# Projections finished in their own step, turned tiles in free projection banks, transposes ahead of the values

## What was changed

VectorE finishes a projection (its low part, or the output added to y) in the step that makes it, behind the row maxima, and no more at the start of the next. In a hole the two turned tiles go to the two projection banks. Before a bank is written, TensorE waits for whoever used it last. In a full step the transposes stand ahead of the values. The first batch's second norm (bias, statistics, root, scaling) moves from the last group to the one before it, its load one group earlier, and a small exponential stands behind the self attention's last root.

```diff
--- before.py
+++ after.py
@@ -150,11 +150,11 @@
         self.softmax = [sc.sb(n, [P, 2, T]) for n in ("negmax", "den", "rden")]
 
 
-def add_bo(nc, held, u, c):
+def add_bo(nc, held, u, c, tiles=None):
 
     x2, T = held.x2[:, u, :, :], held.norm2.T
     nc.gpsimd.wait_ge(held.y_loaded[u], 16 * c + 16)
-    for i in range(T):
+    for i in range(T) if tiles is None else tiles:
         nc.gpsimd.tensor_tensor(x2[:, i, :], x2[:, i, :], held.bo[:, :], ALU.add).then_inc(held.norm2.summed, 1)
 
 
@@ -197,7 +197,7 @@
     strip = sc.sb("strip", [P, (2 * T - 1) * P])
     ones = sc.sb("ones", [P, P], F32R)
     negmax, den, rden = sc.sb("negmax", [P, T]), sc.sb("den", [P, T]), sc.sb("rden", [P, T])
-    norm = Norm(sc, T, D)
+    norm, unused = Norm(sc, T, D), sc.sb("unused", [P, 1])
     wraw, craw = sc.sb("wraw", [P, NWP, D]), sc.sb("craw", [P, K, S])
 
 
@@ -429,7 +429,12 @@
             x1_hi_tile(b, 0)
             x1_hi_tile(b, 1)
 
+    def scalar_exp_table():
+        act.wait_ge(norm.have_std, NB)
+        act.activation(unused[:, :], norm.std[:, 0:1], ACT.Exp, scale=0.0)
+
     me.scalar_begin, me.scalar_batch, me.x1_hi_tile = scalar_begin, scalar_batch, x1_hi_tile
+    me.scalar_exp_table = scalar_exp_table
 
 
 
@@ -770,9 +775,25 @@
 
         return step >= 0 and SCHEDULE[g][step] is None
 
-    def item_before(g, step):
-
-        return SCHEDULE[g][step - 1] if step else SCHEDULE[g - 1][-1] if g else PROLOGUE[-1]
+
+
+    BANK = {item: ("proj", n % 2) for n, item in enumerate(ORDER)}
+    users = list(PROLOGUE)
+    for g, steps in enumerate(SCHEDULE):
+        for step, item in enumerate(steps):
+            pair = [("T", g, 2 * step), ("T", g, 2 * step + 1)]
+            if item:
+                users.append(item)
+                BANK.update({tile: ("turned", e) for e, tile in enumerate(pair)})
+            else:
+                made_so_far = sum(user[0] != "T" for user in users)
+                BANK.update({tile: ("proj", (made_so_far + e) % 2) for e, tile in enumerate(pair)})
+            users += pair
+    users += EPILOGUE
+    BEFORE, latest = {}, {}
+    for user in users:
+        BEFORE[user] = latest.get(BANK[user])
+        latest[BANK[user]] = user
 
     def head_done(g, step):
 
@@ -805,9 +826,10 @@
     k_doubled = [[sc.sem(f"k_doubled{e}{r}") for r in range(2)] for e in range(2)]
     wv_loaded, c_loaded, x_loaded, bias_ready = held.wv_loaded, held.c_loaded, held.x_loaded, held.bias_ready
 
-    def bank_of(item):
-
-        return projp[:, NUMBER[item] % 2, :]
+    def bank_of(user):
+
+        kind, n = BANK[user]
+        return (projp if kind == "proj" else tpsum)[:, n, :]
 
     def sides(e):
 
@@ -909,7 +931,7 @@
                 double_k(g + 1, j)
                 sp.wait_ge(proj_mm, made("Q", g + 1, j))
                 load_pair(wq, wqparts, nh * PAIRS + j + 1, wq_loaded)
-        if g == GROUPS - 2:
+        if g == GROUPS - 3:
             load_x2(0)
         if opens:
             sp.wait_ge(wo_loaded, 16 * K * (h + 1))
@@ -961,9 +983,10 @@
                 split_out(g - 1, PAIRS - 1)
             for j in (LAST_OUT_AT if last else OUT_AT).get(step, []):
                 split_out(g, j)
-            if last and step == 2:
-                pool.wait_ge(held.bo_loaded, 16)
-                add_bo(nc, held, 0, 0)
+            if g == GROUPS - 2 and step < T:
+                if step == 0:
+                    pool.wait_ge(held.bo_loaded, 16)
+                add_bo(nc, held, 0, 0, [step])
 
     def gpsimd_all():
         for t in range(LEAD):
@@ -1010,7 +1033,7 @@
         wait(act, av_mm, TILES * g + t + 1 - LAG)
         if g == t == 0:
             act.wait_ge(before.y_stored, 16 * NB)
-        nc.scalar.copy(pt[:, t % LAG, HI, :], tpsum[:, t % 2, :]).then_inc(pt_hi, 1)
+        nc.scalar.copy(pt[:, t % LAG, HI, :], bank_of(("T", g, t))).then_inc(pt_hi, 1)
 
     def o_first(g, n):
 
@@ -1047,7 +1070,7 @@
                     o_first(*head)
                 pt_hi_tile(g, 2 * step)
                 pt_hi_tile(g, 2 * step + 1)
-            if last and step == 6:
+            if g == GROUPS - 2 and step == 8:
                 held.norm2.root(nc, 0)
             if last and step >= STEPS - 2:
                 ws_hi_part(step - STEPS + 2)
@@ -1057,6 +1080,7 @@
         act.wait_ge(before.lower, (T - 1) * NB)
         proj_hi_part(PROLOGUE[0])
         before.norm.root(nc, NB - 1)
+        before.scalar_exp_table()
         for item in PROLOGUE[1:4]:
             proj_hi_part(item)
         before.x1_hi_tile(NB - 1, 0)
@@ -1130,7 +1154,7 @@
 
     def pt_lo_tile(g, t):
         dve.wait_ge(pt_hi, TILES * g + t + 1)
-        nc.vector.tensor_tensor(pt[:, t % LAG, LO, :], tpsum[:, t % 2, :], as_f32(pt[:, t % LAG, HI, :]),
+        nc.vector.tensor_tensor(pt[:, t % LAG, LO, :], bank_of(("T", g, t)), as_f32(pt[:, t % LAG, HI, :]),
                                 ALU.subtract).then_inc(pt_lo, 1)
 
     def o_second(g, n):
@@ -1159,23 +1183,19 @@
     def norm_first(step):
 
         x2, norm2 = held.x2[:, 0, :, :], held.norm2
-        if step in (3, 4):
-            for i in (2 * step - 6, 2 * step - 5):
-                norm2.stats(nc, 0, i, x2)
-        if step == 6:
+        for i in {3: [0], 4: [1], 5: [2], 8: [3]}.get(step, []):
+            norm2.stats(nc, 0, i, x2)
+        if step == 8:
             norm2.variance(nc, 0)
-        if step == 7:
+        if step == 12:
             norm2.inverse(nc, 0)
-        if step in (7, 8):
-            norm2.scale(nc, x2, x2, (2 * step - 14, 2 * step - 13))
+        norm2.scale(nc, x2, x2, {12: [0], 13: [1, 2], 15: [3]}.get(step, []))
 
     def vector_group(g):
         last = g == GROUPS - 1
         for step in range(STEPS):
             item, tiles, head = SCHEDULE[g][step], ahead(g, step), head_done(g, step)
             left = hole(g, step - 1)
-            if not left:
-                finish(item_before(g, step))
             if item is None:
                 if tiles:
                     max_tile(*tiles[0])
@@ -1191,13 +1211,14 @@
                     rest_of_hole(g, step - 1)
                 for tile in tiles:
                     max_tile(*tile)
+                finish(item)
                 for tile in tiles:
                     recip(*tile)
                 if head:
                     o_second(*head)
                 pt_lo_tile(g, 2 * step)
                 pt_lo_tile(g, 2 * step + 1)
-            if last:
+            if g == GROUPS - 2:
                 norm_first(step)
             if last and step == STEPS - 1:
                 ws_lo_part(0)
@@ -1214,11 +1235,15 @@
         proj_lo_part(PROLOGUE[4])
         before.x1_lo_tile(NB - 1, 2)
         before.x1_lo_tile(NB - 1, 3)
-        for pair in ((0, 1), (2, 3)):
-            for t in pair:
-                max_tile(0, t)
-            for t in pair:
-                recip(0, t)
+        max_tile(0, 0)
+        max_tile(0, 1)
+        recip(0, 0)
+        recip(0, 1)
+        finish(PROLOGUE[5])
+        max_tile(0, 2)
+        max_tile(0, 3)
+        recip(0, 2)
+        recip(0, 3)
         for g in range(GROUPS):
             vector_group(g)
         rest_of_hole(GROUPS - 1, STEPS - 1)
@@ -1233,12 +1258,14 @@
 
 
 
-    def bank_free(item):
-
-        if NUMBER[item] < 2:
+    def bank_free(user):
+
+        other = BEFORE[user]
+        if other is None:
             return
-        other = ORDER[NUMBER[item] - 2]
-        if other[0] == "O":
+        if other[0] == "T":
+            pe.wait_ge(pt_lo, TILES * other[1] + other[2] + 1)
+        elif other[0] == "O":
             pe.wait_ge(wo_out, T * other[1] + other[2] + 1)
         else:
             pe.wait_ge(proj_lo, split(other))
@@ -1292,11 +1319,11 @@
     def turn(g, t):
         n, k = divmod(t, T)
         head = HH * g + n
-        wait(pe, pt_lo, T * head + k - 1)
+        bank_free(("T", g, t))
         for i in range(T):
             if k == 0:
                 pe.wait_ge(p_ready, T * head + i + 1)
-            ins = nc.tensor.transpose(tpsum[:, k % 2, i * P:(i + 1) * P],
+            ins = nc.tensor.transpose(bank_of(("T", g, t))[:, i * P:(i + 1) * P],
                                       prob[:, n % 2, i, k * P:(k + 1) * P], ident[:, :])
         ins.then_inc(t_mm, 1)
 
@@ -1334,9 +1361,9 @@
                 for tile in tiles:
                     scores(*tile)
                 for e in range(2):
+                    turn(g, 2 * step + e)
+                for e in range(2):
                     values_before(g, 2 * step + e)
-                for e in range(2):
-                    turn(g, 2 * step + e)
 
     def tensor_all():
         pe.wait_ge(before.v_lo, T * NB)
```

## What the kernel has to compute

```
x = layernorm(x + self_attention(x))             # batch 8, 512 tokens, width 512
q = (x @ Wq + bq), k = (ctx @ Wk + bk), v = (ctx @ Wv + bv)      # 16 heads of 64
att = softmax((q * b ** -0.5) @ k^T) ; out = (att @ v) @ Wo + bo
x = layernorm(x + out)                           # the second norm
x = layernorm(x + ffn(x))                        # 2 products 512 x 512, gate over 7 experts
```

## Where the time went without the edit

| what | value |
|---|---|
| median of 3 runs | 2000.66 us (1999.54 to 2001.34) |
| profiled execution, its own time | 2001.44 us |
| profiled execution, span | 1999.7 us |
| granted clock of TensorE, mean | 0.994 |
| busy: PE, PEld, DVE, ACT, POOL | 1960.5, 1639.3, 1502.5, 1153.3, 713.7 us |

### Profiler output for the unedited kernel

How to read it: one execution, slowest core, us unless ns; L and a number is a source line. 1 busy time by engine, 2 the same in 40 slices (tenths; PEclk the granted TensorE clock), 3 DMA queues, 4 the chain that set the end, 5 groups by cost and what they waited for, 6 DMA issues and landing times. The chain is left out here.

```text
span 1999.7 us, 29670 instructions
## 1 busy us (share of the span) xinstructions
PE 1960.5 (98%) x9856; PEld 1639.3 (82%) x9856; DVE 1502.5 (75%) x3144; ACT 1153.3 (58%) x2470; POOL 713.7 (36%) x839
## 2 busy tenths in 40 slices
PE   8999999999999999999999999999999999879998
PEld 7888888778888888888888888888888887658887
DVE  5666666777777777777777777777777777767887
ACT  5446544666766666676666667666666766532221
POOL 2222432232333333233333323333332334246663
PEclk9999999999999999999999999999999999989999
DMA  5777777764453626435452744535264454031221
GB/s 211 275 282 288 294 282 295 272 202 133 136 181 93 190 79 200 139 131 190 127 190 79 243 131 139 182 92 190 80 200 137 133 175 131 22 132 43 85 85 64
DMA packets 111223, 326.49 MB, mean 163 GB/s; under 512 B 9056, under 2 KB 9056, under 8 KB 107104
## 3 DMA queue, kind: packets, MB, share of 16 engines
q1 hardware_dynamic: 111072, 324.59, 48.3%
HBM read 207.12 MB, written 83.89 MB: 146 GB/s over the span
## 5 line engine op out<-in xcount | busy, mean ns | idle before, releaser
L938 POOL TENSOR_SCALAR c_prob<-c_prob,all_rden 128x512 f32<-128x512 f32 x512 | 349.2, 694 | 939.5 <-DVE all_rden L1093 938.4
L985 ACT ACTIVATE c_prob<-a_score,all_negmax 128x512 f32<-128x512 f32 x512 | 347.7, 684 | 369.3 <-DVE all_negmax L1087 368.8
L1133 DVE TENSOR_TENSOR c_pt<-a_turned,c_pt 128x512 fp32r<-128x512 f32 x512 | 330.7, 686 | 55.2 <-ACT c_pt L1013 51.5
L1087 DVE TENSOR_REDUCE all_negmax<-a_score 128x1 f32<-128x512 f32 x512 | 328.4, 682 | 6.4 <-PE a_score L1288 2.2
L1288 PE MATMUL a_score<-c_ks,c_qs 128*128 128x512 f32 x1024 | 279.1, 393 | 9.4 <-ACT c_prob L985 9.1
L1312 PE MATMUL a_av<-c_pt,c_vs 128*128 128x512 f32 x1024 | 279.4, 393 | 1.3 <-DVE c_pt L1133 1.3
L1299 PEld LDWEIGHTS a_turned<-all_ident,c_prob 128*128 128x128 f32 x2048 | 239.9, 141 | 49.6 <-DVE c_pt L1133 12.2
L1299 PE MATMUL a_turned<-all_ident,c_prob 128*128 128x128 f32 x2048 | 270.7, 274 | 9.4 <-DVE c_pt L1133 7.6
L1013 ACT CAST c_pt<-a_turned 128x512 fp32r<-128x512 f32 x512 | 274.3, 590 | 4.6 <-PE a_turned L1299 3.1
L1288 PEld LDWEIGHTS a_score<-c_ks,c_qs 128*128 128x128 f32 x1024 | 191.3, 189 | 50.8 <-ACT c_prob L985 10.1
L1093 DVE RECIPROCAL all_rden<-all_den 128x1 f32<-128x1 f32 x512 | 83.8, 164 | 198.1 <-ACT c_prob L985 198.0
(11 more groups left out here) (164 smaller groups left out, 2712.9 us busy)
## 6 DMA issues: line engine op xcount, KB each, us to landing
all_first_buffer<-ctxT_scratch SPq DMA_DIRECT2D x64, 512.0 KB, 7.5
c_wk<-wk_scratch SPq DMA_DIRECT2D x64, 512.0 KB, 3.8
c_wq<-wq_scratch SPq DMA_DIRECT2D x64, 512.0 KB, 4.9
all_second_buffer<-x1T_scratch SPq DMA_DIRECT2D x16, 2048.0 KB, 12.7
c_ks<-c_ks SPq DMA_DIRECT2D x128, 256.0 KB, 3.5
ctxT_scratch<-s_csp SPq DMA_DIRECT2D x8, 2048.0 KB, 7.4
c_y<-y_steps_scratch SPq DMA_DIRECT2D x16, 1024.0 KB, 5.5
y_steps_scratch<-c_y SPq DMA_DIRECT2D x15, 1024.0 KB, 5.5
```

Source lines behind the costliest of these rows:

```text
L938: nc.gpsimd.tensor_scalar(prob[:, n % 2, i, :], prob[:, n % 2, i, :], rden[:, n % 2, i:i + 1], 1.0, ALU.mult, ALU.mult).then_inc(p_ready, 1)
L985: nc.scalar.activation(prob[:, n % 2, i, :], spsum[:, i % 2, :], ACT.Exp, bias=negmax[:, n % 2, i:i + 1], scale=1.0, accum_out=den[:, n % ...
L1087: nc.vector.tensor_reduce(negmax[:, n % 2, i:i + 1], spsum[:, i % 2, :], AX.X, ALU.max, negate=True).then_inc(smax, 1)
L1133: nc.vector.tensor_tensor(pt[:, t % LAG, LO, :], tpsum[:, t % 2, :], as_f32(pt[:, t % LAG, HI, :]), ALU.subtract).then_inc(pt_lo, 1)
```

## On the chip

Run time stayed within half a per cent, down by 0.35%.

The changed kernel takes 1993.23 us (median; 1991.36 to 1995.12), the kernel before, run beside it, 2000.19 us. The ratio is 0.9965, with a 95% interval from 0.9953 to 0.9976: 7 us faster, where 16 were forecast, and inside the stated range. The profiled execution took 1995.12 us, its span is 1993.4 us and the mean granted clock 0.995.

The account below looks back on a forecast made before the run. TensorE was taken to bound the kernel nearly everywhere, with time to win only in steps without a projection. Gains of 18 us, less about 2 us for the norm, gave 16 us off: 1985 us, range 1977 to 1995 us.

Parts of the forecast that it names:

- gives the turned tiles of such a step two more banks: Steps without a projection: two more banks for turned tiles, against 4.9 us of last-group waits for a bank to be emptied.
- Last group, 9 us of idle time and 4 us of clock expected: Last group, seven steps without a projection: 9 us of TensorE idle time removed and 4 us of clock won back.
- First group, 4 us and 1 us expected: First group, three steps without a projection: gains of 4 us idle time and 1 us clock.
- Group before the last, a loss of 2 us expected for the norm: Group before the last: ScalarE waits for the variance and changes its table twice, so TensorE idles about 2 us.
- Full steps, with nothing to be had, as TensorE is busy 400.00 of 400 us: Steps with a projection: TensorE has no idle time at clock 1.00, so reordering there can bring little.
- Transposes 1 us earlier, with 0.5 us of slack left in full steps: Full steps: transposes come four matmuls earlier, the bank is emptied about 0.5 us before it is wanted, nothing lost.
- The way to a slower kernel that was named, 0.15 us lost in each full step: If bank slack is missing in 224 full steps: 34 us lost, 2019 us in all; chance of slower 0.05.

## Afterwards

### Why the prediction was right in direction and wrong in size

The prediction was 1985 us with a range of 1977 to 1995 us, a gain of 16 us. The kernel took 1993.23 us against 2000.19 us.

**The main cause of the small gain: the turned tiles of a hole (a step without a projection) took the banks of the projections, and the projection behind the hole then had to wait for them.** With these tiles put back into their own two banks and all else changed, the kernel took 1981.65 us: sharing cost 11.6 us. Made alone in the kernel before, the sharing cost 23.5 us (2024.08 against 2000.61 us). In the changed kernel it shows as seven waits of about 2 us, 14.0 us together, which cancel what the scores (9.1 us before, 0.9 us after) and the transposes (7.6 us before, 1.2 us after) wait less. TensorE does 12 matmuls in a projection and needs no bank of turned tiles meanwhile; with separate banks ScalarE and VectorE empty the hole's tiles in those 3 us, and with shared banks TensorE stands still for it.

The step that failed is the one that said that the change "gives the turned tiles of such a step two more banks": it took them as free, and so counted 9 us of idle time off the last group and 4 us off the first. The prediction counted the wait that a lent bank takes away and not the one that it makes for its owner, nor that a hole's first tile is emptied only behind a row maximum, an exponential and a copy in the lists of two engines.

Point by point, by groups of the cross attention:

- *Last group, 9 us of idle time and 4 us of clock expected.* It won 4.5 us (91.15 to 86.66 us). TensorE's idle time there fell by 1.1 us and not by 9 (14.2 to 13.1 us): the scores' waits went, and the projections' waits of 8.5 us replaced them. The other 3.4 us are busy time of the matmuls (76.98 to 73.58 us). The granted clock from 1672 to 1760 us rose from 0.94 to 0.96, which is some 1.8 us of 88; where the rest of the 3.4 us comes from is open. This part may also be chance of the one execution profiled: with only the order of values and transposes in full steps put back, the waits were the same 13.0 us, and the group took 89.96 us at a clock of 0.92. With the banks put back this group wins 12.4 us, near the 13 us that were forecast, with waits of 6.8 us and a clock of 0.98.
- *First group, 4 us and 1 us expected.* It lost 2.1 us (83.74 to 85.82 us): three projections behind its holes wait 5.5 us together, and TensorE's idle time rose from 4.0 to 6.8 us. With the banks put back it wins 2.3 us.
- *Group before the last, a loss of 2 us expected for the norm.* It lost nothing (87.48 to 87.20 us). The loss is real where VectorE finishes each projection in the next step: with the norm moved alone the group took 92.40 us, and 92.44 us with all of the change but the early split. The early split (each projection finished in its own step) pays for the norm's new place, and the prediction did not see that tie between two parts of the change. Undoing the norm's move alone made the changed kernel 7.2 us slower (2000.39 us).
- *Full steps, with nothing to be had, as TensorE is busy 400.00 of 400 us.* Wrong by 3.5 us in the 13 groups between the first and the last two. In the kernel before, the weight loads of each group's first output projection wait for the split of the K projection two before it, inside what counts as busy matmul time. This is the timeline of the weight loads before; in the changed kernel that wait is absent:

```profile
551.84 2.62 PEld L1275 LDWEIGHTS a_proj<-c_WO,c_op 128*128 128x128 f32 x12 [0.23 <-DVE c_ks L1112]
```

  Over the middle groups these waits add up, in the kernel before from 545 to 1585 us, to:

```profile
PEld a_proj L1275 <- DVE c_ks L1112: 2.8, 12, 0.2
```

  Neither the shared banks alone nor the norm alone moved the middle groups (1137.3 us for 13), and the order made them longer, so by elimination the split in its own step brought this. The wait of 0.23 us is the larger part of it but not all: with the order put back as well, where the profile shows no wait of a weight load in these groups, a group takes 87.09 us, 0.39 us less than before. What the rest is stays open, and the split was not moved alone.

  The Trainium skill says in "Perfetto Trace Analysis", section "Identifying the Most-Contended Engine", that matmul busy time is no good measure of how close TensorE is to its limit, and that the busy share of weight loads is a better one. The trace agrees on the first: from 1000 to 1400 us the matmuls are 400.00 us busy in both kernels, though a group got 0.3% shorter. On the second it agrees in direction: the weight loads go from 335.69 to 336.18 us, 0.15% more.
- *Transposes 1 us earlier, with 0.5 us of slack left in full steps.* Nearly right: the slack is missing in one step of a group, where the transposes' weight loads wait 0.2 us. With the order put back the middle groups took 87.09 us each in place of 87.21 us: the order costs 0.12 us in a group of 16 steps, 1.5 us in 13 groups. The way to a slower kernel that was named, 0.15 us lost in each full step, did not happen with the split in its own step. With the split put back it did in part: the transposes' weight loads waited 18.6 us in 49 places, 12.2 us in 33 of them between 545 and 1585 us, the 13 middle groups took 12.2 us more, and the kernel 2034.84 us.

With the banks back the kernel took 1981.65 us, below the predicted 1985 us. That does not make the rest of the sum right: it contained no gain in full steps, and a cost of the norm that is not there.

On banks the same page of the Trainium skill advises, under "Matmuls", that independent groups of matmuls rotate through different banks, so that emptying one overlaps the next group's matmuls. The trace agrees in the sense that the hole's tiles and the projection behind it are such groups: with the same banks for both the kernel took 11.6 us more than with different ones. Under "Matmul Optimizations" it asks that all 8 banks be used; here all 8 are in use either way, and what decides is who wants a bank next.

### What to carry to other kernels

Before lending a free bank to another kind of work, look at who wants it next and how long the borrower's tile stays in it: count the whole way through the lists of the engines that empty it, with what stands ahead there. Price parts of a change together where they use the same slack: here the early split was worth 41.6 us beside the others (alone it was not measured), and the norm's move 2.4 us alone but 7.2 us with the others. And a TensorE that shows as busy all the time can still be made faster if its weight loads wait: 3.5 us came off 13 such groups. Look at the weight loads, and at the time that one round of a repeating pattern takes.

### What was not expected of the hardware

The idle time of a short wait is not all of its cost: the clock can fall to its lower level (1.2 of 2.4 GHz) for some of the time behind it. In the changed kernel the twelve matmuls behind the 2.53 us wait at 1688 us took 4.49 us, against 2.90 us for the next twelve, from 1695.12 us, and the granted clock reads 0.89 from 1680 to 1690 us and 0.94 from 1690 to 1700 us. In the kernel before with the shared banks alone, twelve behind a wait of 2.08 us took 4.61 us. Not every such wait did it: behind the first hole of the changed kernel, after 2.02 us, the clock stays at 1.00 from 362 to 412 us. Even the same wait can go either way: behind waits of 2.15 and 2.14 us in the last group of the changed kernel twelve matmuls took 3.01 and 3.02 us, and in the kernel that differs only in the order of values and transposes, behind waits of 2.16 us, they took 4.49 and 4.60 us. That kernel has three such slow sets of twelve in its last group where the changed kernel has one, which is 3.2 of the 3.3 us that the group took longer. So a difference of a few us in one profiled execution can be the clock and not the edit. What tells the cases apart was not tested. The changed kernel's clock behind its wait at 1688 us:

```profile
1680.00:1690.00 10.00, 6.61 (x31) 4.81 (x29) 7.03 (x14) 6.77 (x15) 4.49 (x6) 0.89 0.33 97
1690.00:1700.00 10.00, 10.00 (x51) 8.37 (x50) 5.55 (x11) 4.97 (x10) 1.49 (x3) 0.94 0.09 24
```
